# Attention with a quantised FFN on one core: a new order of the attention's steps, four subtractions on ScalarE, and the FFN's tokens as int16 through DMA

**Trace summary.** How to read it: one execution, slowest core, us unless ns; L and a number is a source line. 1 busy time by engine, 2 the same in 40 slices (tenths; PEclk the granted TensorE clock), 3 DMA queues, 4 the chain that set the end, 5 groups by cost and what they waited for, 6 DMA issues and landing times.

```text
span 200.6 us, 3287 instructions
## 1 busy us (share of the span) xinstructions
PE 148.5 (74%) x1082; PEld 97.3 (49%) x1082; DVE 164.4 (82%) x309; ACT 142.9 (71%) x195; POOL 130.0 (65%) x212
## 2 busy tenths in 40 slices
PE   5979886888779499697789764284888778775380
PEld 5567655676566377475557341131353243332360
DVE  1179799999788947999959598985989999999950
ACT  2026978985699586895769976696799998896220
POOL 4063727279885883877625669879878988997100
PEclk9999999999969958999699998557699999999588
DMA  5999920000000000000000000220234635534311
GB/s 167 320 379 423 400 117 0 7 0 0 3 2 0 3 0 0 3 0 0 0 3 2 0 0 0 52 52 5 52 80 88 149 82 115 120 78 100 83 54 54
DMA packets 20944, 15.02 MB, mean 75 GB/s; under 512 B 15296, under 2 KB 19648, under 8 KB 20416
## 3 DMA queue, kind: packets, MB, share of 16 engines
q1 hardware_dynamic: 20704, 14.42, 24.9%
q10 hardware_dynamic: 224, 0.39, 0.6%
HBM read 9.04 MB, written 2.10 MB: 56 GB/s over the span
## 4 chain that ended last, share of the span: by engine, by line
DVE 41%; POOL 15%; ACT 14%; PE 14%; issue 12%; DMA 2%; DVEq 0%; POOLq 0%; ACTq 0%
DVE c_max L1160 7%; DVE hh L1136 7%; ACT q_x L812 5%; ACT probs L769 4%; POOL u L434 4%; DVE u_max L1041 4%; PE bank L580 3%; POOL half_sum L404 3%; DVE hT L1147 3%; DVE row_max L962 3%; DVE y L1187 3%; DVE row_sum L975 2%; ACT probsT L754 2%; PE wide L587 2%; DMA out<-y 2%
## 5 line engine op out<-in xcount | busy, mean ns | idle before, releaser
L685 PE MATMUL wide<-wT,xqT 128*128 128x512 bf16 x128 | 36.0, 428 | 7.9 <-DVE hh L1136 6.7
L456 POOL TENSOR_TENSOR c_h<-hh,g3b 128x1024 f32<-128x1024 f32 x15 | 35.4, 2361 | 3.4 <-DVE hh L1136 3.3
L404 POOL TENSOR_TENSOR half_sum<-probs 128x512 f32<-128x512 f32 x16 | 20.3, 1270 | 24.9 <-ACT probs L769 24.9
L685 PEld LDWEIGHTS wide<-wT,xqT 128*128 128x128 bf16 x128 | 12.7, 107 | 25.8 <-issue 9.5
L705 PE MATMUL bank<-wT,hT 128*128 128x256 bf16 x112 | 15.9, 289 | 10.4 <-DVE hT L1147 10.4
L580 PE MATMUL bank<-woutT,attnT 128*128 128x256 f32 x64 | 20.0, 466 | 4.2 <-DVE attnT L983 4.2
L885 ACT ACTIVATE sq_junk<-hh,root_x 128x1024 bf16<-128x1024 f32 x16 | 18.3, 1147 | 5.3 <-DVE hh L1136 4.6
L769 ACT ACTIVATE probs<-probs,ln_rstd 128x1024 f32<-128x1024 f32 x16 | 18.4, 1152 | 4.9 <-DVE probs L968 4.8
L812 ACT ACTIVATE q_x<-u,round_c,qs_x 128x256 f32<-128x256 f32 x32 | 16.6, 588 | 7.1 <-issue 3.6
L434 POOL TENSOR_TENSOR u<-xc,g 128x512 f32<-128x512 f32 x16 | 20.0, 1272 | 2.4 <-ACT q_x L812 2.4
L968 DVE TENSOR_TENSOR probs<-wide,row_max 128x1024 f32<-128x1024 f32 x16 | 19.3, 1217 | 1.7 <-PE bank L506 1.6
(11 more groups left out here) (122 smaller groups left out, 303.3 us busy)
## 6 DMA issues: line engine op xcount, KB each, us to landing
out<-y SPq DMA_DIRECT2D x16, 128.0 KB, 2.0
x_sb<-in_x SPq DMA_DIRECT2D x1, 1280.0 KB, 10.3
xT<-in_xT SPq DMA_DIRECT2D x1, 1280.0 KB, 17.5
w_in<-in_w1T SPq DMA_DIRECT2D x1, 1024.0 KB, 12.3
w_in<-in_w2T SPq DMA_DIRECT2D x1, 1024.0 KB, 11.4
w_in<-in_w3T SPq DMA_DIRECT2D x1, 1024.0 KB, 13.5
x_sb<-in_x SPq DMA_DIRECT2D x1, 512.0 KB, 6.4
xT<-in_xT SPq DMA_DIRECT2D x1, 512.0 KB, 7.2
```

The source lines that it names most:

```text
L404: last = g.tensor_tensor(out=half_sum[:, t, :, :], in0=e[:, :, 0, :], in1=e[:, :, 1, :], op=ALU.add)
L456: g.tensor_tensor(out=c_h[:, t, :], in0=hh[:, t, :], in1=g3b[:], op=ALU.mult).then_inc(c_ready, 1)
L685: last = nc.tensor.matmul(wide[:, (w * 2 + n) * 512:(w * 2 + n + 1) * 512], xqT_cols(T, w * DC + c), w_cols[:, c, n * 512:(n + 1) * 512], ...
```

**Timings so far.**

| what | value |
|---|---|
| median of three runs | 201.26 us |
| the profiled execution | 202.36 us, span 200.6 us |
| VectorE busy | 164.4 us (82%) |
| TensorE busy (matmul) | 148.5 us (74%) |
| ScalarE busy | 142.9 us (71%) |
| GpSimd busy | 130.0 us (65%) |
| chain that ended last | DVE 41%, POOL 15%, ACT 14%, PE 14%, issue 12% |
| the 16 products `hh` (one per FFN tile) start | 111.1 to 183.7 us |
| transpose of `q_h` by DMA, x14 | 3.1 us from issue to landing |
| GpSimd `c_h` product, 128x1024, x15 | 2361 ns each |

**Task.**

```python
def _act_quant(x):
    scale = 127.0 / jnp.clip(jnp.max(jnp.abs(x), axis=-1, keepdims=True), 0.0001, None)
    return jnp.clip(jnp.round(x * scale), -128, 127) / scale
def _ternary_quant(w):
    s = jnp.mean(jnp.abs(w))
    return jnp.round(jnp.tanh(w / (s + EPS))) * jnp.arctanh(s)
def _linear_bit(x, w, g):          # _rmsnorm: g * x * rsqrt(mean(x * x) + EPS)
    return einsum('bsd,od->bso', _act_quant(_rmsnorm(x, g)), _ternary_quant(w))

# cross attention: causal scores of 256 queries against 64 keys, softmax, values, Wout
x = x + xattn(_layernorm(x), ctx, Wq, Wkv_expand, Wout)
# FFN
n = _layernorm(x)
h = silu(_linear_bit(n, w1, g1)) * _linear_bit(n, w2, g2)
x = x + _linear_bit(h, w3, g3)
```

**Patch.** The FFN's tokens are quantised to int16, transposed by a DMA that SyncE issues into one buffer `xqT_raw`, and written to `xqT` as bf16 by a DMA that GpSimd issues; TensorE's transposes and ScalarE's copies of them go. Tanh writes int16 weights, and GpSimd issues three DMAs that make them bf16, in place of VectorE's three roundings. The subtraction of the mean (with the sign turned) is ScalarE's for batches 0, 1, 4 and 5 and VectorE's for the others. The half sums and the row sums go tile by tile. Within an iteration both exponentials and the query copy come ahead of the second `probs_T` copy; the terms of arctanh are spread over iterations 2 and 3, its log branch is in iteration 4. The token work of batches 5, 6 and 7 is spread over three FFN slots each (`tokens_of`), with a second buffer for `u`; the work between the stages has a new order.

```diff
+        FIRST = 5
+        ON_ACT = (0, 1, 4, 5)
+        ON_DVE = tuple(b for b in range(B) if b not in ON_ACT)
+        def tokens_of(T):
+            return FIRST + (T - 1) // 3, (T - 1) % 3
+        def u_of(b):
+            return u_other if b >= FIRST and (b - FIRST) % 2 == 0 else u
+        def u_before(b):
+            return b - 1 if b < FIRST else None if b == FIRST else b - 2
...
-        q_x = sb("q_x", [P, TB, 2, D])
+        q_x = sb("q_x", [P, TB, 2, D], i16)
+        xqT_raw = sb("xqT_raw", [P, TB * 2 * DC, P], i16)
...
         def dequantised(b):
-            return max(b + 1, 4)
+            return 4 if b < 4 else 6 if b < 6 else 8
... SyncE
+                def transpose_tokens(b):
+                    need(sp, qx_ready, 2 * b + 2)
+                    need(sp, xqT_ready, 16 * b)
+                    sp.dma_start_transpose(xqT_raw[:], q_x[:].rearrange("p t w d -> p (t w d)")).then_inc(xqT_in, 16)
+                for b in range(FIRST - 1):
+                    transpose_tokens(b)
                 for T in range(NT + 3):
                     if T < LAST:
                         transpose_hidden(T, T % TB)
+                    if T % 3 == 0 and FIRST - 1 + T // 3 < B:
+                        transpose_tokens(FIRST - 1 + T // 3)
... GpSimd
+                def ternary(i):
+                    need(pool, tanh_ready, i + 1)
+                    g.dma_start(wT[:, i * WN:(i + 1) * WN], tern[i]).then_inc(tern_ready[i], 16)
...
+                def cast_tokens(b):
+                    need(pool, xqT_in, 16 * (b + 1))
+                    n = TB * 2 * DC * P
+                    g.dma_start(xqT[:].rearrange("p t n k -> p (t n k)")[:, b * n:(b + 1) * n],
+                                xqT_raw[:].rearrange("p n k -> p (n k)")).then_inc(xqT_ready, 16)
...
                 def iteration(j):
...
+                    if 0 <= j - 4 < 3:
+                        ternary(j - 4)
+                    if from_(j, 4):
+                        cast_tokens(j - 4)
                     if from_(j, 2):
                         scaled(j - 2)
+                    if j == 2:
+                        series((11, 9, 7, 5))
+                    if j == 3:
+                        series((3, 1))
+                    if j == 4:
+                        log_branch()
                     if live(j + 1):
                         half_sums(j + 1)
...
                 def slot(T, t, b):
+                    a, step_ = tokens_of(T)
                     if live_tile(T) and not last_tile(T):
                         gained(T, t)
-                    if t == 0 and late(b + AHEAD):
-                        factor(b + AHEAD)
-                        scaled(b + AHEAD)
                     if live_tile(T):
                         scales(T, t, b)
-                    if t == 1 and late(b + AHEAD):
-                        token_scale(b + AHEAD)
+                    if T > 0 and a < B:
+                        if step_ < 2:
+                            scaled_tile(a, step_)
+                        else:
+                            if a > FIRST:
+                                factor(a)
+                            token_scale(a)
+                    if step_ == 1 and a - 1 < B:
+                        cast_tokens(a - 1)
... TensorE
                     probs_T(j, 0)
-                    if from_(j, 3):
-                        need(pe, rT_ready, j)
-                        tokens_T(j - 3, bank5)
                     if from_(j, 1):
                         project(j - 1)
                     probs_T(j, 1)
-                    if from_(j, 3):
-                        need(pe, xqT_ready, j - 2)
                     if live(j + 2):
                         query(j + 2)
+                    if live(j + 2):
+                        mask(j + 2)
+                    recip_T(j)
                     weigh(j)
-                    if live(j + 2):
-                        mask(j + 2)
-                    recip_T(j)
...
+                probs_T(7, 0)
                 need(pe, shifted, 2 * B)
                 up(0, 0, 0, 0)
-                up(0, 0, 0, 1)
-                probs_T(7, 0)
                 project(6)
                 probs_T(7, 1)
-                up(1, 1, 0, 0)
+                up(0, 0, 0, 1)
                 weigh(7)
                 recip_T(7)
-                tokens_T(4, bank7)
-                slot(0, 0, 0)
+                up(1, 1, 0, 0)
+                up(1, 1, 0, 1)
                 project(7)
-                tokens_T(5, bank7)
-                need(pe, bank4_free, B)
+                up(2, 0, 1, 0)
                 schedule(slot)
... ScalarE
                 def quantise(b):
...
-                            last = a.activation(q_x[:, t, w, :], u[:, t, w, :], ACT.Identity,
-                                                scale=qs_x[:, t, w:w + 1], bias=round_c[:, 0:1])
+                            last = a.activation(q_x[:, t, w, :], u_of(b)[:, t, w, :], ACT.Copy,
+                                                scale=qs_x[:, t, w:w + 1])
+                def centre(b):
+                    need(act, b_stats, b + 1)
+                    need(act, u_ready, 2 * b)
+                    for t in range(TB):
+                        last = a.activation(xc[:, t, :], x_sb[:, tile_cols(b, t)], ACT.Identity, scale=-1.0,
+                                            bias=fb_mv[:, t, 0:1])
+                    last.then_inc(xc_act, 1)
                 def iteration(j):
                     if from_(j, 2):
                         recip_T_copy(j - 1)
+                    if j < 5:
+                        weight_tanh(j - 2)
                     if from_(j, 3):
                         quantise(j - 3)
                     recip_widen(j)
                     probs_T_copy(j, 0)
-                    if from_(j, 3):
-                        tokens_T_copy(j - 3, bank5)
-                    if live(j + 1):
-                        exponentials(j + 1, 0)
+                    exponentials(j + 1, 0)
+                    exponentials(j + 1, 1)
+                    query_copy(j + 2)
                     probs_T_copy(j, 1)
-                    if live(j + 1):
-                        exponentials(j + 1, 1)
-                    if live(j + 2):
-                        query_copy(j + 2)
+                    if j - 1 in ON_ACT:
+                        centre(j - 1)
...
                 recip_T_copy(5)
                 quantise(3)
...
+                probs_T_copy(7, 0)
+                centre(5)
                 silu(0, 0, 0)
-                probs_T_copy(7, 0)
                 probs_T_copy(7, 1)
-                quantise(4)
                 recip_widen(7)
+                square(0, 0, 0)
+                recip_T_copy(7)
                 silu(1, 1, 0)
-                recip_T_copy(7)
-                tokens_T_copy(4, bank7)
-                square(0, 0, 0)
-                quantise(5)
-                tokens_T_copy(5, bank7)
                 schedule(slot)
... VectorE
                 def sums(b):
-                    need(dve, half_ready, b + 1)
-                    v.tensor_reduce(out=row_sum[:], in_=half_sum[:], op=ALU.add, axis=AX.X).then_inc(sums_ready, 1)
+                    for t in range(TB):
+                        need(dve, half_ready, TB * b + t + 1)
+                        v.tensor_reduce(out=row_sum[:, t, :], in_=half_sum[:, t, :, :], op=ALU.add,
+                                        axis=AX.X).then_inc(sums_ready, 1)
...
-                ternary(0)
...
-                ternary(1)
...
-                ternary(2)
...
                 def slot(T, t, b):
...
-                    if front:
+                    if step_ == 2 and a < B:
                         token_max(a)
                         token_recip(a)
...
-                    if measured:
+                    if step_ == 0 and FIRST < a < B:
                         centre(a)
-                    if front:
-                        dequant(a, 1)
+                    if step_ == 1 and a - 1 in (5, 7):
+                        dequant(a - 2, 2)
```

More of the change, by code:

```diff
@@ L145, in build_program @@
         ln_in, ln_out, ath_steps, ath_ready = map(sem, ("ln_in", "ln_out", "ath_steps", "ath_ready"))
-        tanh_ready, tern_ready = sem("tanh_ready"), sem("tern_ready")
-        AHEAD = 6
+        tanh_ready = sem("tanh_ready")
+        tern_ready = [sem(f"tern{i}_ready") for i in (1, 2, 3)]
+        FIRST = 5
+        ON_ACT = (0, 1, 4, 5)
+        ON_DVE = tuple(b for b in range(B) if b not in ON_ACT)
         def from_(b, first):
             return not isinstance(b, int) or b >= first
-        def late(b):
-            return isinstance(b, int) and AHEAD <= b < B
+        def tokens_of(T):
+            return FIRST + (T - 1) // 3, (T - 1) % 3
         def live(b):
             return not isinstance(b, int) or b < B
+        def u_of(b):
+            return u_other if b >= FIRST and (b - FIRST) % 2 == 0 else u
+        def u_before(b):
+            return b - 1 if b < FIRST else None if b == FIRST else b - 2
```

(118 more changed lines are left out.)

72 lines of the change are left out of this document (31 added, 41 removed).

**After the run.** Change in run time: -4.4%.

The changed kernel takes 191.87 us, the median of four runs (190.78 to 192.55), where the kernel before took 201.20 us on the same chip. The ratio is 0.956, with a 95% interval of 0.950 to 0.963 (these ratios can differ by some thousandths from the quotient of two medians).

A forecast was written before the change was run, and what follows sets the result against it. The prediction took the attention to be shared closely by three engines and tied by order, and the FFN's steady pace to be VectorE's. Sum: 201.3 - 6 - 4 = 191.3 us; predicted 191.5 us, range 185 to 199 us.

The forecast's parts named there:

- the two mechanisms in the attention: Attention: TensorE loses its 9.4 us wait before token transposes; VectorE loses three roundings (3.6 us) and four mean subtractions.
- Six microseconds in the attention: Attention iterations: near 11.6 us in place of 12.8, over five iterations 6 us, as wait and VectorE's work partly overlap.
- Four microseconds between the stages: Between attention and FFN: first two products lie 10.5 us apart; moving token work into FFN slots gains 4 us.
- Slots 1 to 9: FFN slots with three batches' token work, not two: GpSimd about 4.9 us a slot, 39 us for eight, as before.
- the eleven issues: GpSimd's eleven DMAs, attention's end and first ten slots: over 2 us each would give about 204 us; slower by over 2%: 0.08.
- The last tiles keep their pace: Last FFN tiles: pace unchanged, the steady FFN pace being VectorE's 3.84 us; no gain or loss entered in the sum.

**Why the prediction was right in its total and wrong in its terms.**

The forecast was 191.5 us and the kernel takes 191.87 us, against 201.20 us before (ratio 0.956, 0.950 to 0.963). The direction and the two mechanisms in the attention held. The total fits so closely by luck: the attention gave 3.2 us more than forecast, the stretch between the stages 3.5 us more, and the last tiles, forecast to change nothing, cost 6.5 us.

**The main cause.** The gain is the attention's: its last iteration starts 9.2 us earlier, and the span is 11.1 us shorter. It comes from two reliefs, of which neither is enough alone. With the tokens by DMA alone the last iteration started 4.2 us earlier and the kernel took 197.08 us in place of 200.82. With VectorE relieved alone (weights rounded by DMA, four means subtracted on ScalarE) it started 4.8 us earlier and the kernel took 197.74 us in place of 199.72. With VectorE's work alone put back into the changed kernel, the first FFN product came 7.0 us later and the kernel took 199.41 us: 7.5 of the 9.3 us are lost again. So the same relief was worth 2.0 us by itself and 7.5 us with the tokens by DMA and the new order in place. With the tokens by DMA alone TensorE's 9.4 us in front of the token transposes turned into 9.2 us in front of the projection, for VectorE's `attnT`; with both changes that wait is 1.8 us.

**Six microseconds in the attention: the mechanism right, the size too small.** The prediction said that the freed wait (9.4 us) and VectorE's saved work (some 7 us) partly cover each other, and put an iteration at 11.6 us in place of 12.8, over five (its first sentence gave 13 to 15 us for the same iterations). The last five measured 12.8 us before and 11.3 after, 7.1 us, and 2.0 us of the 9.2 lie ahead of them. Each relief alone is worth about half or two thirds of its raw size at the last iteration: 4.2 and 4.8 us, 9.0 in sum, and the new order of exponentials, query copy and reciprocal transposes adds 1.6 us by itself, which the prediction had not priced. The three parts sum to 10.6 us and the whole is 9.2. The steps do cover each other in the total time, but behind the attention: VectorE's relief alone kept 3.0 of its 4.8 us by the second product, as ScalarE and GpSimd then held the token work of batches 4 and 5 and VectorE waited 5.15 us for it.

A part of the attention's gain is TensorE's clock, which the prediction did not name. From 60 to 80 us the mean granted clock was 0.83 before and 1.00 after, with TensorE busy for 84% and 80% of the stretch. In the kernel before it stood at the lower level, 0.50, from 71 to 75 us: one projection took 3.73 us in place of 1.99 and the transposes behind it 1.80 in place of 1.09, VectorE waited 3.9 us for the two, and that iteration was the longest (15.4 us). That puts some 2.4 us of the 9.2 on the clock in this iteration, an estimate from these rows; a slower projection at 57.4 us, for which VectorE waited 0.9 us, adds to it. How much of this belongs to the change is open. With VectorE relieved alone the same projection still took 3.44 us, with the tokens alone 1.99, and other executions of the kernel before, at clocks of 0.92 to 0.93, had spans 1.5 to 3.7 us shorter than the profiled one (0.903). No run held the clock fixed.

**Four microseconds between the stages: too small.** From the last maxima to the second product it was 24.3 us before and 16.8 us after. Of these 7.5 us, 5.7 lie between the first two products; they belong to the spread of the token work of batches 5 to 7 over three slots each, since they are missing (11.1 us in place of 4.8) when the changed kernel gets the old token schedule back.

**Slots 1 to 9: the number held, its reason is not shown.** GpSimd was put at 4.9 us a slot, 39 us for eight. Measured: 39.0 us from the second to the tenth product, 38.9 before. But the single slots took 3.0 to 6.7 us, GpSimd and VectorE were both busy for some 90% of the stretch (35.5 and 35.0 of 39.0 us), and from 117 us on the chain that ended last runs through VectorE and not GpSimd. A DMA issue on GpSimd, put near 1 us, is busy for 0.59 us on average over the eight of the tokens; the eleven issues, feared as the way to a slower kernel, cost less than assumed.

**"The last tiles keep their pace": the step that failed.** The tenth to the fourteenth product took 21.9 us, where four steady tiles take 15.4. The spread puts batch 7's token work into slots 7 to 9, its quantising into slot 10, its dequantising terms and the cast's issue into slot 11, and the prediction priced nothing there. VectorE's timeline divides the 6.5 us: 2.6 us are its own instructions for batch 7 (largest value, reciprocal, dequantising terms), which the kernel before had done earlier; 2.8 us are casts of `hT` that lasted longer; 1.1 us are waits behind the late dequantising terms (for silu, then for a down product). GpSimd's instructions have almost no gap between them from 109 to 156 us, so its 2.36 us `c_h` products slide into the place where VectorE casts `hT`: the cast of 0.66 us took 2.58 us and ended 0.3 us after GpSimd's product, and another took 1.53 us and ended 0.3 us after one too. Where no such product ran beside it, the cast took 0.41 us. With the dequantising terms moved one slot up, ScalarE's wait of 4.24 us for them fell to 0.41, but the stretch only to 20.5 us, and a VectorE product of 8 columns lasted 2.33 us beside GpSimd's 2.35; the kernel took 193.11 us. So the wait on the terms was the small part. With the old token schedule in the changed kernel the stretch took 15.4 us again, which shows that the spread work is the cause; how it divides into VectorE's own work and casts held up beside GpSimd is read from the timelines, and no run took GpSimd's work alone away in those slots.

The Trainium skill's page "SBUF — State Buffer", section "Who interferes with whom", says that VectorE in a two-port mode, which a cast can enter, and GpSimd shut each other out for a whole instruction, and that a VectorE instruction with two inputs in SBUF contends with a GpSimd instruction that reads SBUF. The trace agrees for both kinds: the cast (2.58 us) and the 8-column product (2.33 us) both last to the end of the GpSimd product beside them or just past it.

**The spread as a whole nets about nothing.** With the old token schedule in the changed kernel the second product came 6.1 us later and the sixteenth 0.3 us later, and the kernel took 192.32 us, against 191.87 with the spread. Against the kernel before, measured at other times, the ratios are 0.967 and 0.956, so up to 2 us for the spread are not ruled out; the spans (189.3 and 189.5 us) show none. So the 4 us forecast between the stages are, as far as these runs show, not a gain of the whole kernel: they were won and paid back. Beside the attention's gain, 1.8 us came ahead of the first product and 1.0 us in the tail.

**What to carry to other kernels.**

When one engine's wait disappears, look at what it waits for next before adding the gain up: here 9.4 us in front of one instruction became 9.2 us in front of another, until the second engine was relieved as well. Price a chain of hand-ordered stages by marks (the same instruction in each stage) in both traces and not by the total, since a total can agree while the stages do not. Work that is spread into a later stage is only free if no engine there is without gaps for as long as it lasts, and on GpSimd also if nothing long slides beside VectorE's short casts.

**What the runs showed of the hardware that was not expected.**

- TensorE's granted clock can sit on the path that sets the time even while TensorE is busy for 74% of the span: at 0.50 a projection of eight matmuls took 3.73 us in place of 1.99, and VectorE waited 2.91 us for it.
- A GpSimd-issued DMA that casts 256 KB from int16 to bf16 landed 3.2 us after its issue (median of eight) and kept GpSimd busy for 0.59 us; those of 512 KB for the weights landed in 3.1 to 5.0 us.
- Writing the quantised tokens as int16 made ScalarE's instruction of 256 columns shorter: 500 ns (Copy, no bias) in place of 588 ns (Identity with a bias, float32 out). The two differ in function, bias and output type at once, so which of them does it is open.
- VectorE's short instructions lengthen beside GpSimd's long ones by as much as the rest of the GpSimd product: 8 columns took 2.33 us where GpSimd's product had just begun and 0.38 us where it had 0.37 us left.
